# Soft mixture of experts inside a four-layer kernel: slots' logits shifted in place, experts' outputs added in two halves, roots on GpSimd

## Time and profile before

| | before |
|---|---|
| device time, median of 3 (lowest to highest) | 422.71 us (422.06 to 443.72) |
| profiled execution: slowest core 428.9 us, core 3 417.2 us | page's span 428.5 us |
| PE busy | 389.0 us, 91% of the span |
| DVE / ACT / POOL busy | 271.6 / 237.8 / 183.9 us |
| 318 to 372 us, units and first expert: PE, ACT, DVE busy | 50.14, 38.54, 35.98 of 54 us |
| 382 to 428.9 us, experts: PE, ACT, DVE busy | 42.67, 15.45, 24.47 of 46.9 us |
| closing additions on DVE, 8 of 128x128 | 2.16 us together |
| a small DVE operation of `split_shift`, 128x8 | 0.17 to 0.18 us, one each 0.2 us |
| a table load of ACT | 1.28 us |

### The profile page before, as it was taken

One profiled execution on the slowest core, in us unless ns is written; L12 is line 12 of the kernel. 1 busy time (PEld: TensorE's weight loads), 2 busy tenths in 40 slices (PEclk: granted clock), 3 DMA queues, 4 the chain that ended last, 5 costly groups with the idle time before them and its releaser, 6 DMA issues. The chain is left out here.

```text
span 428.5 us, 6315 instructions; the slowest of 8 cores (417.2 to 428.9 us)
## 1 busy us (share of the span) xinstructions
PE 389.0 (91%) x2195; PEld 306.3 (71%) x2195; DVE 271.6 (63%) x634; ACT 237.8 (55%) x490; POOL 183.9 (43%) x187
## 2 busy tenths in 40 slices
PE   6999979999989999898799678987778998999996
PEld 2334368877778877676587577976646776899995
DVE  5587579867644832665776667567778667355454
ACT  3777668567636486787453430114476777765420
POOL 2340455477644576554683627002014623434420
PEclk9888888888877888999999989998999999999999
DMA  6895040000000000000000593000110000000001
GB/s 147 217 236 170 2 147 2 0 0 2 1 1 2 0 0 2 1 1 2 0 0 2 183 291 116 0 2 0 31 70 0 2 2 2 2 2 2 0 2 49
DMA packets 18926, 18.07 MB, mean 42 GB/s; under 512 B 2704, under 2 KB 15344, under 8 KB 18768
## 3 DMA queue, kind: packets, MB, share of 16 engines
q1 hardware_dynamic: 18752, 17.62, 14.5%
q10 hardware_dynamic: 144, 0.07, 0.1%
HBM read 17.15 MB, written 0.52 MB: 41 GB/s over the span
## 5 line engine op out<-in xcount | busy, mean ns | idle before, releaser
L1069 POOL TENSOR_TENSOR m_hT_low<-m_hs,m_hT_high 128x512 fp32r<-128x512 f32 x63 | 84.1, 1338 | 57.5 <-ACT m_hT_high L995 57.4
L1204 DVE TENSOR_TENSOR m_hs<-m_hs,bank 128x512 f32<-128x512 f32 x64 | 43.7, 683 | 60.1 <-ACT m_hs L989 34.8
L989 ACT ACTIVATE m_hs<-bank 128x512 f32<-128x512 f32 x64 | 38.4, 600 | 26.8 <-PE bank L134 26.6
L995 ACT CAST m_hT_high<-m_hs 128x512 fp32r<-128x512 f32 x64 | 39.5, 618 | 14.6 <-DVE m_hs L1204 14.6
L2182 DVE SCALAR_TENSOR_TENSOR second_work<-bank,kept_bu,second_work 128x256 f32<-128x256 f32 x32 | 14.0, 479 | 22.3 <-ACT second_work L1928 22.2
L1467 POOL CAST l_slots_high<-l_slots_now 128x512 fp32r<-128x512 f32 x8 | 4.9, 609 | 53.8 <-DVE l_slots_now L2085 53.8
L924 PE MATMUL bank<-m_hT_high,down_high 128*128 128x512 f32 x64 | 27.2, 425 | 0.2 <-DVE m_hT_low L1272 0.2
L926 PE MATMUL bank<-m_hT_high,down_low 128*128 128x512 f32 x64 | 27.0, 422 | 0.0
L925 PE MATMUL bank<-m_hT_low,down_high 128*128 128x512 f32 x64 | 27.0, 422 | 0.0
L1928 ACT ACTIVATE second_work<-bank,kept_bg 128x256 f32<-128x256 f32 x32 | 13.4, 471 | 23.5 <-PE bank L134 23.5
L1613 PE MATMUL bank<-l_xT_high,seT 128*128 128x256 f32 x64 | 21.5, 337 | 1.9 <-DVE l_xT_low L2028 1.9
(11 more groups left out here) (527 smaller groups left out, 1181.1 us busy)
## 6 DMA issues: line engine op xcount, KB each, us to landing
stage<-in_w_gate_dram SPq DMA_DIRECT2D x8, 256.0 KB, 4.6
stage<-in_w_up_dram SPq DMA_DIRECT2D x8, 256.0 KB, 5.2
stage<-in_w_down_dram SPq DMA_DIRECT2D x8, 256.0 KB, 6.7
wg<-in_Wg_dram SPq DMA_DIRECT2D x1, 2048.0 KB, 9.2
wu<-in_Wu_dram SPq DMA_DIRECT2D x1, 2048.0 KB, 16.9
second_work<-in_bd_dram SPq DMA_DIRECT2D x1, 1024.0 KB, 5.9
const<-in_const_dram SPq DMA_DIRECT2D x1, 704.0 KB, 7.7
X<-in_x_dram SPq DMA_DIRECT2D x2, 256.0 KB, 4.9
```

The source lines that it names most:

```text
L989: nc.scalar.activation(hs[m % DEPTH][:, :], gate_bank[m % 2][:, :], ACT.Silu).then_inc(s["silu"], 1)
L995: nc.scalar.copy(hT[m % DEPTH][0][:, :], hu[m % DEPTH]).then_inc(s["hh"], 1)
L1069: nc.gpsimd.tensor_tensor(hT[m % DEPTH][1][:, :], hu[m % DEPTH], hT[m % DEPTH][0][:, :].bitcast(F32), ALU.subtract).then_inc(s["h"], 1)
L1204: v.tensor_tensor(hu[m % DEPTH], hs[m % DEPTH][:, :], up_bank[m % 2][:, :], ALU.mult).then_inc(s["hu"], 1)
```

```diff
-                norm.square_root(act, nc, 0)
-                load_set(3, ACT.Exp)
+                norm.inverse_root(pool, nc, 0, exponent)       # POOL: pow(-0.5), then mean * root
...
                 def slot_logits(u):
-                    if u:
-                        pe.wait_ge(s["zs"], u)
+                    if u == 1:
+                        pe.wait_ge(second_group.s["xadd"], 1)
                     for j in range(2):
+                        if u >= 2:
+                            pe.wait_ge(s["CT"], 2 * (u - 2) + j + 1)
...
-                def shifted_slot_logits(b, j):
...
-                    for k in range(2):
-                        part_product(bank[:, k * SEQ:(k + 1) * SEQ], cut(seT, (2 * j + k) * P, P), cut(xT, b * SEQ, SEQ), k == 0, False)
-                        for t in range(2):
-                            last = mm(part(bank, 2 * k + t), part(sel, 2 * HALF + t), rows[0][:, :], start=False, stop=k == 1 and t == 1)
+                def shift_slots(u):
+                    pe.wait_ge(s["rows"], u + 1)
+                    pe.wait_ge(s["zs"], u + 1)
+                    for j in range(2):
+                        for k in range(2):
+                            for t in range(2):
+                                last = mm(part(slot_bank[u % 2][j], 2 * k + t), part(sel, 2 * HALF + t), rows[u % 2][:, :], start=False, stop=True, skip_group_check=True)
+                        last.then_inc(s["CT_ps"], 1)
...
                 for u in range(UNITS):                          # PE
-                    if u == TURN:
-                        turn(1)
-                    turn_parts(u)
-                    if u + 1 < UNITS:
-                        slot_logits(u + 1)
-                    if u == 0:
-                        project_out(G)
+                    if u:
+                        turn_parts(u)
+                    if u + 1 < UNITS and u:
+                        slot_logits(u + 1)
                     shift_tokens(u)
-                    if b:
-                        shifted_slot_logits(b - 1, 2 * h)
+                    shift_slots(u)
+                    if u == TURN:
+                        turn(1)
                     spread_sums(u)
-                    if b:
-                        shifted_slot_logits(b - 1, 2 * h + 1)
                     if u + 1 < UNITS:
                         token_logits(u + 1)
                     slots(u)
-                turn_parts(UNITS)
...
                 gate_up(1)
-                for j in range(HALF // 2):
-                    shifted_slot_logits(NSEQ - 1, j)
                 down(0)
-                for j in range(HALF // 2, HALF):
-                    shifted_slot_logits(NSEQ - 1, j)
...
                 for u in range(UNITS):                          # DVE
...
-                    split_shift(u + 1)
                     if u + 1 < UNITS:
                         token_max(u + 1)
+                        split_shift(u + 1)
...
                     if e + 1 < E1:                              # DVE, experts
                         hidden(e + 1)
+                    if e == 2 * PHASE + 2:
+                        token_scales()
+                        add_half(range(4))
                     expert_out(e)
+                    if e == 2 * PHASE + 2:
+                        add_half(range(4, 2 * NSEQ))
```

More of the change, by code:

```diff
@@ L193, in shift, with shift_on_vector @@
             last = nc.scalar.activation(to[:, t * P:(t + 1) * P], values[:, t * P:(t + 1) * P], ACT.Identity, bias=self.mean[:, t:t + 1], scale=self.rstd[:, t:t + 1])
+        return last
+    def shift_on_vector(self, dve, nc, values, to, i):
+        dve.wait_ge(self.inverse, i + 1)
+        for t in range(i * TPI, (i + 1) * TPI):
+            last = nc.vector.tensor_scalar(to[:, t * P:(t + 1) * P], values[:, t * P:(t + 1) * P], self.rstd[:, t:t + 1], self.mean[:, t:t + 1], ALU.mult, ALU.add)
         return last
@@ L1319, in delta_and_soft @@
         bkv, bo = kept["bkv"], kept["bo"]
-        hwo, hbg, ones, scratch = sb("hwo", D), sb("hbg", 1), sb("ones", 1), sb("scratch", 5)
+        hwo, hbg, ones, scratch, exponent = sb("hwo", D), sb("hbg", 1), sb("ones", 1), sb("scratch", 5), sb("exponent", TPI)
         second_start = DeltaStart(nc, "d", start_tiles[0:8], start_tiles[8:10], start_columns(sb("columns", sum(START_COLS))),
@@ L1341, in delta_and_soft @@
         wloaded = sem("wloaded")
-        d = {n: sem("delta_" + n) for n in "padz one bo half xn_next".split()}
+        d = {n: sem("delta_" + n) for n in "padz one minus bo half xn_next".split()}
         mixture = [A["Wg1"].rearrange("e h f -> h e f"), A["Wu1"].rearrange("e h f -> h e f"),
@@ L1372, in delta_and_soft @@
         shift, rest = [sb(f"shift{h}", NSHIFT) for h in range(2)], sb("rest", NSHIFT)
-        mx, zs = ([sb(f"{n}{h}", HALF) for h in range(2)] for n in ("mx", "zs"))
+        zs = [sb(f"zs{h}", HALF) for h in range(2)]
         rz = [sb(f"rz{h}", 512) for h in range(2)]
-        mxn, nmn, zn, en = (sb(n, 4 * NSEQ) for n in ("mxn", "nmn", "zn", "en"))
-        mt, yz = sb("mt", 2 * NSEQ), sb("yz", 2 * NSEQ)
+        nmn, en = sb("nmn", 4 * NSEQ), sb("en", 4 * NSEQ)
+        mt, zn, zt, ys = sb("mt", 2 * NSEQ), sb("zn", 2 * NSEQ), sb("zt", 2 * NSEQ), sb("ys", 4 * NSEQ)
         EC = NSEQ * S1
+        EW = P + 2
+        PHASE = SCH // 2
         DD, unread, CT0, rest_T = carve(first_work, 2 * SLOTS, 4 * 512, SCH * SEQ, STEP)
         OWN, AFTER = 2, 2
-        after = [FC1 * EC] * 4 + [AFTER * 2 * F1] + [NSEQ * P] * 2 + [E1 * D]
+        after = [FC1 * EC] * 4 + [AFTER * 2 * F1] + [NSEQ * EW] * 2 + [E1 * D]
         *CT, hg0, hg1, hh0, hh1, _, eo0, eo1, bd = carve(second_work, *((NSEQ - 1) * [SCH * SEQ] + after))
@@ L1410, in slots_of, with y_tile, bank_tiles @@
             return part[:, :].rearrange("p (e b s) -> p b e s", e=E1, b=NSEQ)[:, b, h * E1 // 2:(h + 1) * E1 // 2]
-        names = ("padz xng xn1 xn xT_ps xTh xTr xT lT_ps mxn nmn mt lS_ps mx nmx zs zn nshift shift rz_ps rz part rows_ps rows "
-                 "D_ps CT_ps D CT sl_ps slots slots_high slT early_high w_high w_low gate_ps up_ps gelu h dn_ps bias eo y_ps yz en0 en yadd")
+        names = ("padz xng xn1 xn xT_ps xTh xTr xT lT_ps nmn mt lS_ps nmx zs zn shift rz_ps rz part rows_ps rows "
+                 "D_ps CT_ps D CT sl_ps slots slots_high slT early_high w_high w_low gate_ps up_ps gelu h dn_ps bias sums eo y_ps zt ys en0 en half_added yadd")
         s = {n: sem(n) for n in names.split()}
-        slot_bank, tok_bank, slots_bank, rows_bank, CT_bank = banks[0:2], banks[2:4], banks[5], banks[6], (banks[4], banks[7])
-        turned_bank = (slots_bank, CT_bank[0])
+        slot_bank, tok_bank, slots_bank, rows_bank = (banks[0:2], (banks[7], banks[4])), banks[2:4], banks[5], banks[6]
         gate_bank, up_bank = (banks[0], banks[2]), (banks[1], banks[3])
-        down_bank, y_bank = (slots_bank, rows_bank), CT_bank
+        down_bank, y_bank = [slots_bank[:, n * EC:(n + 1) * EC] for n in range(2)], (banks[4], banks[7], rows_bank)
+        def y_tile(i, n=P):
+            return y_bank[i // 3][:, i % 3 * EW:i % 3 * EW + n]
+        def bank_tiles(i):
+            return min(i // 3 * 3 + 3, 2 * NSEQ)
+        by_half = lambda col: col[:, :].rearrange("p (n h) -> p n h", h=2)
         def started(B, engine, name):
@@ L1605, in turn @@
                         pe.wait_ge(s["xn1"], 1)
+                        pe.wait_ge(s["slots"], TURN)
                     else:
@@ L1608, in turn @@
                     for t in range(TPI):
-                        last = tr(part(turned_bank[i], t), part(xn, i * TPI + t), ident)
+                        last = tr(part(slots_bank, t), part(xn, i * TPI + t), ident)
                     last.then_inc(s["xT_ps"], 1)
@@ L1774, in down @@
                     pe.wait_ge(s["h"], e + 1)
[L1775 to L1776 removed]
+                    if e:
+                        pe.wait_ge(s["eo"], 2 * e)
                     for c in range(NSEQ // 2):
                         for f in range(FC1):
[L1779 removed]
+                            last = mm(down_bank[e % 2][:, c * P:(c + 1) * P], part(hh[e % 2], f * NSEQ // 2 + c), part(W[2], e * FC1 + f), start=f == 0, stop=f == FC1 - 1)
                     last.then_inc(s["dn_ps"], 1)
@@ L1783, in combine @@
                     pe.wait_ge(s["eo"], 4 * k + 4)
+                    first, n = k % PHASE == 0, EW if k < PHASE else P
                     if k == 0:
-                        pe.wait_ge(s["CT"], HALF * NSEQ)
+                        pe.wait_ge(s["CT"], 2 * UNITS)
+                        pe.wait_ge(s["sums"], 2)
+                        pe.wait_ge(s["rows"], UNITS)
                     for b in range(NSEQ):
+                        if k == PHASE:
+                            pe.wait_ge(s["half_added"], bank_tiles(2 * b + 1))
                         for t in range(2):
[L1788 to L1791, removed]
+                            i = 2 * b + t
```

(64 more changed lines are left out.)

124 lines of the change are left out of this document (45 added, 79 removed).

## The result

| | before | after |
|---|---|---|
| device time, median of 22 runs each | 423.04 us | 421.00 us |
| ratio of the times, 95% interval | | 0.9943 (0.992 to 0.9966) |
| profiled execution, page's span | 428.5 us | 416.2 us |
| PE busy in it | 389.0 us | 367.0 us |
| DVE / ACT / POOL busy | 271.6 / 237.8 / 183.9 us | 265.0 / 222.2 / 187.5 us |

The account below looks back on a forecast made before the run. The prediction took PE as nearly full, with a latency chain through four engines beside it. It summed 3.8 + 2 + 1.5 - 2 - 2 - 0.3 to about 3 to 4 us saved, 422.7 to 418.8 us, range 412 to 424.5.

Parts of the forecast that it names:

- What the deleted matmuls were worth: In the units, removing the second slot logits takes only about 1 us of PE's work off each unit's 7.6 us chain.
- The new cycle of a unit: Token logits, second maximum, split, transpose, slot logits, shift, exponential: about 7.3 us, gaining 0.3 us in each of seven units, 2 us.
- The early units: Where table loads and late norms stood, perhaps 1.5 us gained beside the 0.3 us of each unit.
- The second turn: Turning the second half of the tokens in the slots' bank costs what it cost before.
- Ahead of the first unit: Second slot logits now wait for the attention's last addition, 2 us lost.
- the power on POOL: The power on POOL and the ones' columns together cost under 0.5 us.
- Between the experts: Logit matmuls and their shifts removed there: 4.2 us, of which 3.8 counted as saved since the first down product awaits its gelu.
- In the experts: Scales (1.2 us) and four additions (1.1) stand ahead of an expert's copy for which down waits: 2 us lost.

## Why the forecast held: two of its terms were off and cancelled

**The main cause.** The change shortens the work, but most of what it wins is handed back by waits that it makes. Won, in the two traces: 7.7 us in the units (shift 0 to 2 and shift 3 to 7) and 2.6 us between the last unit and the first down product. Handed back: 2.5 us net where the second turn shares the slots' bank, 2.6 us ahead of the first unit and 0.8 us net in the experts. That leaves 4.4 us in the traces and 2.0 us between the timed medians. The largest part handed back was shown by taking the second turn out of that bank: done in two steps, the first a unit earlier, through free columns of another bank, it left the units at 47.2 us for 51.6, and the kernel had a ratio to before of 0.9809 (0.976 to 0.9858), where the changed kernel had 0.9943 in another set of runs. Some of this was lost again behind: the experts took 58.1 us for 56.5, at a lower clock.

**What the deleted matmuls were worth: wrong in its reason.** The forecast said that PE's own work cost each unit's chain 1 us, since PE came free for the token logits 1 us after the exponential. With the second logits left out of the kernel before, and only the selector matmuls kept, the units kept their 7.65 us to the tenth, PE busy 24.16 of 30.60 us for 29.19. A second chain had the same length: exponential, ACT's sums over slots, then DVE's split of the shifts and only behind it the token maxima, ACT's token sums, next shift; and on the same ACT the copy of the spread sums stood behind the slot sums. The forecast went from the token logits straight to the maxima and passed over that split; in the very unit that it read, the first logits were complete at 344.40 us and DVE, busy with the split until 345.25, took their maxima from 345.17. Removing work from one of two equally long chains gives nothing.

The Trainium skill says in "Perfetto Trace Analysis", section "Identifying the Most-Contended Engine", that the busy share of matmuls is not a good measure of how close one is to the roofline, because pipelined matmuls look smaller in a trace. The busy share misled here as well, for a reason of this kernel's own: PE was busy 29.19 of 30.60 us in the kernel before, and taking away 5 us of that changed nothing.

**The new cycle of a unit: the right chain, mis-sized.** Forecast was 7.3 us for 7.6, measured 6.77. The chain of the forecast is the one that closes the cycle: token logits, last maximum, split of the shifts, transpose, slot logits, shift, exponential. In every later unit of the changed kernel the transpose starts right when DVE's split is done (340.56 and 340.61 us in one of them). Its terms came out 0.5 us shorter together: the split's operations took 1.0 us where 1.15 was counted, the slot logits 1.5 for 1.7, and there was less between the steps. PE's own order is almost as long: the transpose follows the first slot matmul after 1.86 us, where it took 1.72 in the kernel before with the split long done. PE does token logits (1.5 us), slots (1.85), transpose and slot logits (1.6) and the three sets of selector matmuls (1.3) back to back, with a wait of only 0.51 us for the exponential. So work on PE counts again: the same second logits, put back into the changed kernel as dead work, lengthen each unit to 7.96 us and bring the kernel to 1.0088 (1.0044 to 1.0131) of before. Turning round the order of split and maxima alone in the kernel before gave 1.0031 (0.9995 to 1.0068). So in the units the deletion pays only with the new order of work, and that order only with the deletion.

**The early units: right that they held more, too small.** I counted 1.5 us for late table loads and norms, beside the 0.3 us of every unit. Shift 0 to shift 2 went from 17.5 to 13.6 us, 3.9 us less: two units of 6.8 us, with nothing left on top. Part of this is the second turn, which stood in this stretch before and now stands behind it.

**The second turn: the step that failed on the other side.** The forecast said that it costs what it cost before. In the kernel before, the interval that held it was 8.9 us long between intervals of 8.5 and 8.7, so it cost some 0.3 us. It costs 4.4 us in the changed kernel, 11.2 for 6.8 us. The turned tokens stand in the bank that the spread sums need next, so PE waits 3.11 us for three passes of DVE over 512 columns, and the token logits stand behind the spread sums. Timeline of the changed kernel, core 2:

```profile
311.60 0.61 PE L1631 MATMUL bank<-const,XN 128*128 128x128 f32 x4
...
312.25 0.81 DVE L2037 TENSOR_SCALAR l_xT_high<-bank,kept_gain,kept_bias 128x512 fp32r<-128x512 f32 x1 [0.67 <-PE bank L1631]
...
313.88 1.29 DVE L2041 TENSOR_SCALAR l_xT_low<-first_work,kept_bias 128x512 fp32r<-128x512 f32 x1
...
315.32 0.59 PE L1695 MATMUL bank<-l_rows,sel 96*128 96x128 bf16 x4 [3.11 <-DVE l_xT_low L2041]
315.66 0.78 PE L1635 MATMUL bank<-seT,l_xT_high 128*128 128x512 f32 x1
```

The last of the three passes is itself slower than it was. In the kernel before the same pass took 0.49 us in the second turn, with nothing running on POOL:

```profile
313.60 0.49 DVE L2028 TENSOR_SCALAR l_xT_low<-first_work,kept_bias 128x512 fp32r<-128x512 f32 x1
```

In the changed kernel POOL scales the tokens at that moment, from 313.63 us for 1.26 us, and the pass takes 1.29 us; in the first turn, where POOL scales beside it in both kernels, it takes 1.30 and 1.31. So 0.8 us of the wait go with POOL's work beside it; this was not tried by itself.

After the wait a token-logit matmul takes 0.63 us instead of 0.40: the clock has been lowered. PE's stretches of 4 us on the same core (length, PE busy, granted clock):

```profile
312.00:316.00 4.00, 0.89 (x7) 0.88 0.00 2
316.00:320.00 4.00, 4.00 (x10) 0.69 0.00 0
320.00:324.00 4.00, 3.50 (x35) 1.00 0.02 4
```

PE was idle for most of the first stretch, then worked part of the second at 1.2 instead of 2.4 GHz. The unit of the turn pays for the wait twice, once idle and once slow: the six token-logit matmuls take 2.7 us instead of 1.5. With the turn in two steps through another bank that unit ran at 1.00.

The Trainium skill, "PSUM — Partial Sum Buffer", section "PSUM bank collisions raise a hardware error", says that two engines must not be in one bank and partition at once, even on different columns. By that rule a bank shared by two engines needs an ordering wait whatever the columns; here the spread sums overwrite the very columns of the turned tokens, so the wait is needed in any case, and the trace shows its price, 3.11 us. The two-step turn keeps to the same rule, because the next transpose of the rows is ordered behind the copies anyway.

**Ahead of the first unit: 2 us forecast, 2.6 us measured, for partly other reasons.** I put the 2 us to the second slot logits behind the attention's last addition and gave the power on POOL under 0.5 us with the columns of ones. The trace has 0.87 us of wait for the addition and 0.73 for the output before it. The power takes 1.02 us and the product behind it 0.20, where root and reciprocal took 0.20 and 0.18, so the scaling starts 1.64 us after the variance instead of 0.64, 1.0 us later. Timeline of core 2, first the kernel before, then the changed one:

```profile
279.77 0.16 DVE L176 TENSOR_TENSOR last_rstd<-last_rstd,last_sq 128x4 f32<-128x4 f32 x1
...
279.96 0.20 ACT L180 ACTIVATE last_rstd<-last_rstd 128x4 f32<-128x4 f32 x1 [7.98 <-DVE last_rstd L176]
...
280.41 1.12 DVE L205 TENSOR_SCALAR XN<-X,last_mean,last_rstd 128x128 f32<-128x128 f32 x4
```

```profile
278.14 0.16 DVE L176 TENSOR_TENSOR last_rstd<-last_rstd,last_sq 128x4 f32<-128x4 f32 x1
...
278.45 1.02 POOL L185 TENSOR_TENSOR last_rstd<-last_rstd,l_exponent 128x4 f32<-128x4 f32 x1 [20.65 <-DVE last_rstd L176]
...
279.54 0.20 POOL L187 TENSOR_TENSOR last_mean<-last_mean,last_rstd 128x4 f32<-128x4 f32 x1
279.78 1.11 DVE L200 TENSOR_SCALAR XN<-X,last_rstd,last_mean 128x128 f32<-128x128 f32 x4 [1.14 <-POOL last_mean L187]
```

With the first root back on ACT the first shift came 0.9 us earlier at best, 1.4 on average. The Trainium skill, "Perfetto Trace Analysis", section "Optimizing GPSIMD Operations", advises to prefer other engines where possible; for this step the trace agrees, since the table load that the power saves ran on ACT while nobody waited for it. The second root was not moved by itself in any run.

**Between the experts: about right.** 3.8 us were forecast for the logits there. The first down product comes 2.6 us earlier after shift 7, and the 2.1 us that PE spent on the logits behind it are gone too; what these were worth by themselves is not shown, since the new waits fall into the same stretch.

**In the experts: right in mechanism, one wait short.** I had 2 us for the scales and four additions ahead of a copy for which `down` waits; PE waits 2.2 us there. I missed the last expert: no gate and up products stand ahead of its down product, so it waits 1.1 us for the copy out of the one bank:

```profile
403.47 1.13 PE L1799 MATMUL bank<-wd,second_work 128*128 128x128 f32 x8 [1.11 <-DVE second_work L2211]
```

With the first half's addition left out, the long wait went and the experts took 54.0 us for 56.5; this short one stayed.

**Why the total held: by luck.** As written the forecast's terms, 3.8 + 2 + 1.5 - 2 - 2 - 0.3, add up to 3.0 us, and the 418.8 us take 3.9 us off. From shift 0 to shift 7 the kernel before takes 56.8 us, the changed one 51.6, and 47.2 with the turn's 4.4 us taken away. So the units by themselves gave 9.6 us where 3.5 were forecast, 6.1 more, and the turn took back 4.4 that were not in the sum. The rest came out near its terms: 2.6 us lost ahead of the units for 2.3, and 1.8 us won from shift 7 to the end for 1.8. Two misses of 6.1 and 4.4 us that had nothing to do with each other happened to cancel in part. The timed medians show less than the stages, 2.0 us saved where the forecast took off 3.9; why is not known.

## What to carry to other kernels

Before you count a deleted instruction as a gain, follow the loop once with that instruction gone, through every engine and in each engine's own order: if another chain closes with the same length, the deletion buys nothing until that order is changed as well. Where a change gives up a bank of PSUM, ask who needs the bank next and how long the reader holds it: here one shared bank handed back 4.4 us, more than the 3.8 us won in four units. A wait that leaves PE idle for some microseconds can be paid a second time in the clock behind it: the one of 3.1 us was, on all eight cores, and the one of 2.2 us in the experts was not in the changed kernel and was on six cores once the turn was mended.

## What the runs showed of the hardware that I had not expected

A stretch in which PE is thinner but never long idle kept its clock: 24.16 us busy of 30.60 at a granted clock of 1.00, with no wait over 0.9 us. A stretch with 0.89 us busy of 4 was followed by one at 0.69. The same event also differs from core to core: from the addition to the first shift, the changed kernel takes 21.3 to 21.4 us on four cores and 23.5 to 23.7 on three others, which run the same instructions (22.5 on the last), and the granted clock is what differs. Stretches of 4 us of PE on core 2 and then on core 4, after the same wait:

```profile
280.00:284.00 4.00, 2.82 (x12) 0.62 0.00 0
284.00:288.00 4.00, 2.90 (x25) 0.96 0.00 0
```

```profile
280.00:284.00 4.00, 2.43 (x14) 0.69 0.00 0
284.00:288.00 4.00, 2.68 (x13) 0.50 0.00 0
288.00:292.00 4.00, 4.00 (x22) 0.53 0.00 0
```

Core 2 is back near full clock from 284 us on; core 4 runs at 1.2 GHz through nearly all of 284 to 292. Since the metric is the slowest core, each wait that can lower the clock gives eight cores a chance to be the slow one. That this is why the timed gain is smaller than that of the traces was not tested.
